# Routing choices moved ahead of the attention sums, with other stages, places and pauses, in a gated cross-attention and mixture-of-experts kernel

## The chip, the core and the metric

The kernel runs on one core of a Trainium2 chip. The metric is the device time of one execution in microseconds (us); lower is better. The engines of a core are named as in the profile: PE (TensorE), DVE (VectorE), ACT (ScalarE), POOL (GpSimd) and SP (SyncE). Each works through its own list of instructions in order, and they wait for each other on semaphores.

## The reference

The inputs are 4096 tokens (64 sequences of 64) of 128 numbers and a context of 64 x 64 tokens of 64 numbers. There are 8 experts with weights of 128 x 512 and 512 x 128.

```python
x = x + tanh(g_xattn) * attention(layernorm(x), ctx, ctx)   # per sequence, one head, softmax over 64 keys
h = layernorm(x)                                            # 4096 x 128
route = sigmoid(h @ Wr + br)                                # 4096 x 8
best = argmax(route, axis=1)                                # the first of equal ones
y = gelu(h @ W1[best]) @ W2[best]                           # one expert for each token
x = x + tanh(g_ffn) * max(route, axis=1) * y
```

## The kernel before, in words

**Attention.** The 4096 tokens are 32 tiles of 128 tokens, worked on in 8 groups of 4 (`GT`, `NG`). A loop over `k` runs on PE, ACT and DVE alike, each with its own written-out order. For group `k`, PE makes scores (`scores`, bank_s), values, the projection of the next group, the transposes of the probabilities, and the weighted sums (`attend`, banks_o). DVE takes the row maxima (`row_maxima`), ACT the exponentials (`exp_scores`). DVE adds the sums of group `k - 1` to x (`sums`, `residual`), takes its mean and variance (`stats2_of`, `aggregate2`, `variance2`), and POOL raises the variance to -1/2 (`rstd2`).

**Routing.** For group `k - 2`, DVE scales the logits, ACT takes their tanh (`tanh_logits`, ahead of the group's exponentials), and DVE chooses the expert in eight dependent steps (`choose`, interleaved with the statistics by `choose_and_stats`, after the row maxima). PE then turns the choice into a running count for each expert (`prefix`, which stands ahead of `attend` in PE's order), DVE makes a row number of it (`place_of_group`, `place_rows`), and POOL scatters the rows of the group into a buffer in DRAM, one region for each expert, by an indirect DMA for each tile of 128 tokens (`scatter_rows`). POOL writes a pause between two scatters, a memset of 400 columns (`pause`).

**Tiles.** The regions are read back in 39 tiles of 128 rows, each of one expert, in four stages (`STAGES`): 5 tiles once 3 groups are scattered, 4 more after 4 groups, 8 more after 6, and the last 22 after all 8. DVE works out for each stage which rows and which expert a tile has (`copy_counts` to `shift_last_tiles`, tiny operations of one partition, each linked to the one before). SP waits for the table of the stage (`table_ready`) and for the scatters (`scattered`), loads the places into registers (L312) and starts the loads (L315). For each tile DVE normalises (`normalise_tile`), PE transposes, DVE copies (`copy_transposed`), PE multiplies up (`up`), ACT applies gelu, PE multiplies down (`down`), DVE adds (`residual2`), and POOL scatters the result into the output (`scatter_tile`), with a pause after each. POOL's list holds all 32 row scatters ahead of the 39 result scatters.

The last two groups' routing is done among the first tiles, between `residual2(0)` and `residual2(8)` on DVE. PE's order is kept `lead(j)` = 3, later 2, tiles ahead of `down(j)`. Where PE would stand still, `keep_busy` has it multiply the identity.

Of the kernel before, what the change touches and what calls it, by code (L numbers as in the profile page):

```python
# [5 lines left out]
P = 128  # L6
# [8 lines left out]
GT = 4  # L15
# [16 lines left out]
def attention_moe(nc, x, ctx_in, g_xattn, g_ffn, Wq, bq, Wk, bk, Wv, bv, Wr, br, W1, W2, out):  # L32
# [16 lines left out]
    STAGES = [(NG - 5, 5), (NG - 4, 9), (NG - 2, 17), (NG, FFN_TILES)]  # L49
# [4 lines left out]
    BATCHES = [(0, 0, 5), (1, 5, 4), (2, 9, 4), (2, 13, 4), (3, 17, 6), (3, 23, 6), (3, 29, 5), (3, 34, 5)]  # L54
# [4 lines left out]
    RSTD2_AT = {2: 2, 5: 3, 8: 4, 11: 5, 14: 6, 18: 7}  # L59
# [14 lines left out]
    with ExitStack() as stack:  # L74
# [6 lines left out]
        def bank(name, n=1):  # L81
# [6 lines left out]
        wk_sb = sb("wk_sb", [KA, D])  # L88
# [3 lines left out]
        bq_row = sb("bq_row", [1, P])  # L92
# [8 lines left out]
        ones_b = sb("ones_b", [P, P], BF16)  # L101
        minus_half = sb("minus_half", [P, GT])
# [33 lines left out]
        route = sb("route", [P, GT, E])  # L136
# [69 lines left out]
        warm_ps = bank_s[:, 0:P]  # L206
# [9 lines left out]
            sem("expert_w_in"))  # L216
        ident_ready, centring_ready, zeroed, ctx_ones, consts_ready, ids_ready, table_consts = (
# [24 lines left out]
        scaled_done, logits_ready, routing, onehot_ready, place_done, placed = (  # L242
            sem("scaled_done"), sem("logits_ready"), sem("routing"), sem("onehot_ready"),
            sem("place_done"), sem("placed"))
        ROUTING = 7
# [23 lines left out]
        def column(g, c):  # L269
            return rows[:, group(g), E + c:E + c + 1]  # L270

# [15 lines left out]
        def _(sp):  # L287
# [22 lines left out]

            def load_tiles(first, n):
                sp.reg_load(at_regs[0:n], tile_at[0:1, first:first + n])  # L312
# [15 lines left out]
        def _(pool):  # L328
# [35 lines left out]
            def normalise(g):  # L364
                pool.wait_ge(rstd1_ready, g + 1)
                after(pool, xnT_done, g - NORMED)
                for t in range(*norm_split(g)):
                    at = g * GT + t
                    nc.gpsimd.tensor_scalar(xn[g % NORMED][:, t, :], x_of(g, t), no_shift[:], mv1[:, at, 2:3],  # L369
                                            ALU.add, ALU.mult).then_inc(xn_ready_pool, 1)  # L370
# [28 lines left out]
            normalise(5)  # L399
# [22 lines left out]
            def pause():  # L422
# [4 lines left out]
                nc.gpsimd.memset(unused[:], 0.0).then_inc(paused, 1)  # L427
# [10 lines left out]
            for at in range(NG * GT):  # L438
# [6 lines left out]
                if at in RSTD2_AT:  # L445
                    rstd2(RSTD2_AT[at])
                else:
                    pause()
            for j in range(FFN_TILES):
                scatter_tile(j)  # L450
                if j < FFN_TILES - 1:
                    pause()

        @block.scalar
        def _(act):
            act.dma_start(wk_sb[0:KD, :], Wk).then_inc(fold_w_in, 16)
            act.dma_start(wk_sb[KD:KA, :], bk.rearrange("(a d) -> a d", a=1)).then_inc(fold_w_in, 16)
            act.dma_start(bq_row[:], bq.rearrange("(a d) -> a d", a=1)).then_inc(fold_w_in, 16)
# [81 lines left out]
            normalise(0)  # L540
            act.wait_ge(gates_spread, 1)
            nc.scalar.activation(tanh_gates[:], gates_ps, ACT.Tanh).then_inc(gates_ready, 1)
            copy_xnT(0)
# [4 lines left out]
            for k in range(NG):  # L548
                if live(k - 2):
                    tanh_logits(k - 2)  # L550
# [736 lines left out]
```

## Time and profile before

| | |
|---|---|
| median of 3 runs | 154.2 us (152.91 to 155.43) |
| the profiled execution's own time | 152.51 us |
| its span, first to last instruction | 150.7 us |
| busy in the span | PE 131.6, POOL 125.5, DVE 99.5, ACT 77.5 us |
| first tile transposed on PE | 58.45 us |
| first and last result scatter begin on POOL | 86.93 and 148.11 us |

The profiled execution is one execution on the chip, taken by the hardware profiler; its rows are in microseconds from the first instruction of the program. In a row, L433 is line 433 of the kernel; x4 is the number of instructions in the row; what stands in brackets is the idle time of the engine just ahead and what ended it. A busy PE isn't PE at its peak. An engine that isn't on the path that sets the end may stand idle at no cost.

### The profile page before, as it was taken

How to read it: one execution, taken by the hardware profiler on the slowest of the kernel's cores; microseconds unless marked ns; L12 is line 12 of the kernel's file. 1: busy time of each engine (PE TensorE's matmuls, PEld its weight loads, DVE VectorE, ACT ScalarE, POOL GpSimd, SP SyncE). 2: the span in 40 equal slices, each digit the busy share in tenths (PEclk: the TensorE clock that was granted, in tenths of full speed). 3: DMA queues.
4: the chain of work that ended last, by engine and by line, in shares of the span. 5: the costliest groups of instructions: out<-in, count | busy, mean ns of one | idle time of the engine just before them, and what ended most of it. 6: DMA issues, size and time to landing. Idle time of an engine off the chain costs nothing.

```text
span 150.7 us, 4240 instructions
## 1 busy us (share of the span) xinstructions
PE 131.6 (87%) x1225; PEld 117.5 (78%) x1225; DVE 99.5 (66%) x542; ACT 77.5 (51%) x174; POOL 125.5 (83%) x209
## 2 busy tenths in 40 slices
PE   5999989988988795969749999979889999989980
PEld 5777856865756694869739999879779999979970
DVE  0799999879898987887629955353646454546330
ACT  0666397677475446561622364455165565545310
POOL 6649996789879678868989989989899899899875
PEclk9999999999999959999995999999999999999999
DMA  4999999921111051311144115454311110110000
GB/s 121 233 267 278 324 330 293 281 72 41 37 36 40 20 126 36 85 45 55 39 110 127 39 57 138 111 136 111 105 47 35 40 38 18 57 35 35 33 5 0
DMA packets 20080, 15.20 MB, mean 101 GB/s; under 512 B 6606, under 2 KB 16978, under 8 KB 20058
## 3 DMA queue, kind: packets, MB, share of 16 engines
q1 hardware_dynamic: 17328, 10.59, 27.0%
q0 software_dynamic: 2272, 4.27, 8.4%
q8 instruction: 11, 0.18, 0.5%
q10 hardware_dynamic: 458, 0.08, 0.3%
q14 instruction: 11, 0.09, 0.2%
HBM read 10.12 MB, written 5.26 MB: 102 GB/s over the span
## 4 chain that ended last, share of the span: by engine, by line
POOL 41%; issue 19%; PE 18%; DVE 10%; DMA 3%; ACTq 2%; SPq 2%; ACT 2%; POOLq 0%; DVEq 0%
POOL out_dram L433 18%; POOL unused L427 9%; PE banks_o L1172 7%; POOL scratch L408 4%; POOL xn L369 3%; POOL rows L404 3%; POOL mv L362 3%; PE banks_v L1163 2%; DMA scratch<-rows,row_at 2%; PE bank_s L1081 1%; PE bank_q L1163 1%; DVE rows L677 1%; DVE stats L690 1%; SPq L312 1%; PE bank_p L1163 1%
## 5 line engine op out<-in xcount | busy, mean ns | idle before, releaser
L1172 PE MATMUL banks_o<-w_sb,hT 128*128 x312 | 43.0, 283 | 2.1 <-issue 2.1
L1172 PEld LDWEIGHTS banks_o<-w_sb,hT 128*128 128x128 f32 x312 | 39.3, 198 | 2.7 <-issue 2.6
L408 POOL DMA_INDIRECT scratch<-rows,row_at x32 | 31.5, 985 | 5.7 <-issue 5.2
L905 DVE SCALAR_TENSOR_TENSOR tok<-banks_o,tok 128x128 f32<-128x128 f32 x39 | 13.6, 350 | 31.0 <-PE banks_o L1172 23.0
L427 POOL MEMSET unused<- 128x400 f32 x64 | 29.3, 457 | 0.1
L480 ACT COPY w_now<-w_sb 128x512 f32 x39 | 23.7, 612 | 4.7 <-issue 2.4
L433 POOL DMA_INDIRECT out_dram<-tok,token_at x22 | 21.5, 977 | 4.3 <-issue 4.3
L894 DVE TENSOR_SCALAR tokn<-tok 128x128 f32<-128x128 f32 x39 | 19.7, 505 | 2.3 <-DMA tok<-scratch 2.3
L1163 PE MATMUL banks_v<-toknT,w_now 128*128 128x128 f32 x160 | 21.1, 275 | 0.0
L1163 PEld LDWEIGHTS banks_v<-toknT,w_now 128*128 128x128 f32 x160 | 19.4, 192 | 0.0
L537 ACT ACTIVATE hT<-banks_v 128x512 f32<-128x512 f32 x20 | 11.9, 597 | 14.5 <-PE banks_v L1163 10.3
L433 POOL DMA_INDIRECT out_dram<-tok x17 | 16.6, 979 | 2.9 <-issue 2.7
L1155 PE MATMUL bank_x<-ident,tokn 128*128 128x128 f32 x39 | 11.1, 286 | 6.1 <-DVE tokn L894 4.3
L404 POOL TENSOR_TENSOR rows<-rows,minus_half 128x4 f32<-128x4 f32 x8 | 8.3, 1037 | 5.2 <-DVE rows L742 5.1
L901 DVE COPY toknT<-bank_x 128x128 f32<-128x128 f32 x39 | 10.9, 280 | 2.5 <-PE bank_x L1155 2.5
L362 POOL TENSOR_TENSOR mv<-mv,minus_half 128x4 f32<-128x4 f32 x8 | 8.1, 1018 | 4.2 <-DVE mv L595 4.2
L1155 PEld LDWEIGHTS bank_x<-ident,tokn 128*128 128x128 f32 x39 | 5.5, 142 | 7.7 <-DVE tokn L894 6.0
L524 ACT ACTIVATE probs<-bank_s,minus_max 128x64 f32<-128x64 f32 x32 | 7.4, 314 | 7.5 <-DVE minus_max L641 7.0
L537 ACT ACTIVATE hT<-bank_q 128x512 f32<-128x512 f32 x10 | 5.9, 593 | 10.0 <-PE bank_q L1163 10.0
L677 DVE SCALAR_TENSOR_TENSOR rows<-banks_o,inv_sum,x_all 128x136 f32<-128x136 f32 x32 | 11.0, 352 | 0.0
L1163 PE MATMUL bank_q<-toknT,w_now 128*128 128x128 f32 x80 | 11.0, 282 | 0.0
L537 ACT ACTIVATE hT<-bank_p 128x512 f32<-128x512 f32 x9 | 5.4, 597 | 9.9 <-PE bank_p L1163 6.4
(162 smaller groups left out, 262.2 us busy)
## 6 DMA issues: line engine op xcount, KB each, us to landing
tok<-scratch SPq DMA_DIRECT2D x39, 66.0 KB, 2.3
x_all<-in_x_dram SPq DMA_DIRECT2D x8, 256.0 KB, 4.5
w_sb<-in_L_ffn_W_dram SPq DMA_DIRECT2D x1, 2048.0 KB
ctx<-in_ctx_dram SPq DMA_DIRECT2D x8, 128.0 KB, 4.2
scratch<-pad_rows SPq DMA_DIRECT2D x1, 528.0 KB
scratch<-rows,row_at POOLq DMA_INDIRECT x32
out_dram<-tok,token_at POOLq DMA_INDIRECT x22
out_dram<-tok POOLq DMA_INDIRECT x17
```

The costliest lines, as they stand in the source:

```text
L362: nc.gpsimd.tensor_tensor(rstd, var, minus_half[:].unsqueeze(2), ALU.pow).then_inc(rstd1_ready, 1)
L404: nc.gpsimd.tensor_tensor(column(g, RSTD), column(g, RSTD), minus_half[:].unsqueeze(2), ALU.pow).then_inc(rstd2_ready, 1)
L408: nc.gpsimd.indirect_dma_start(out=scratch, out_offset=bass.IndirectOffsetOnAxis(ap=row_at[:, g * GT + t:g * GT + t + 1], axis=0), in_=row ...
L427: nc.gpsimd.memset(unused[:], 0.0).then_inc(paused, 1)
L433: nc.gpsimd.indirect_dma_start(out=out_tok, out_offset=bass.IndirectOffsetOnAxis(ap=at, axis=0), in_=tok[j][:, 0:D], in_offset=None, bound ...
L480: nc.scalar.copy(w1_now[j % DEEP][:], w1_sb[:, bass.ds(w_at[j], F)]).then_inc(w1_copied, 1)
L537: nc.scalar.activation(hT[j % DEEP][:], h_ps[j % DEEP], ACT.Gelu).then_inc(gelu_done, 1)
L894: nc.vector.tensor_scalar(tokn[j % 2][:], tok[j][:, 0:D], tok[j][:, MEAN:RSTD], tok[j][:, RSTD:SCALE], ALU.subtract, ALU.mult).then_inc(to ...
L905: nc.vector.scalar_tensor_tensor(out=tok[j][:, 0:D], in0=y_ps[j % 2], scalar=tok[j][:, SCALE:TOKEN], in1=tok[j][:, 0:D], op0=ALU.mult, op1 ...
L1155: nc.tensor.transpose(tT_ps, tokn[j % 2][:], ident[:]).then_inc(toknT_done, 1)
L1163: last = nc.tensor.matmul(h_ps[j % DEEP][:, c * P:(c + 1) * P], w1_now[j % DEEP][:, c * P:(c + 1) * P], toknT[j % DEEP][:], start=True, st ...
L1172: last = nc.tensor.matmul(y_ps[j % 2], hT[j % DEEP][:, c * P:(c + 1) * P], w2_sb[:, bass.ds(w_at[j] + c * D, D)], start=(c == 0), stop=(c ...
```

## The change

- **Stages:** 5 tiles after 3 groups as before, then 8 more after 5 groups, 8 more after 7, and the last 18 after all 8; the batches in which registers are loaded follow that.
- **Choice:** the separate sigmoid step (`route`) is dropped, since tanh has the same order; seven steps are left. From `k` = 5 on the loop handles the choice of group `k - 3` instead of `k - 2`, interleaved with the sums and ahead of the row maxima. Groups 0 and 1 have written-out orders. Group 5 is chosen after the loop, groups 6 and 7 among tiles 0 and 1.
- **PE:** `prefix` stands behind `project_values` instead of ahead of `attend`; scores wait for neither places nor counts any more; the idle-time multiplications are of a 512-column bf16 tile (`filler`), 2 to 8 at a time, and stand at other points, also among the first tiles.
- **ACT:** `tanh_logits` stands behind the copies of a group instead of ahead of its exponentials.
- **POOL:** `rstd2(0)`, `rstd2(1)` and the square roots and normalisations of group 7 change places, so that the first row scatter comes earlier in the list and three of these pieces take the place of pauses. Pauses stay 400 columns between rows and become 300 between results; after the last 8 results there is none.
- **SP:** the registers of a stage's first batch are loaded ahead of the wait for the scatters, not behind it.
- **DVE at the start:** the statistics of groups 6 and 7 come a group later, and the weights are folded in another order. The bias row of the queries rides on the transpose of the keys' weights.

```diff
-    STAGES = [(NG - 5, 5), (NG - 4, 9), (NG - 2, 17), (NG, FFN_TILES)]
+    STAGES = [(NG - 5, 5), (NG - 3, 13), (NG - 1, 21), (NG, FFN_TILES)]
...
-    BATCHES = [(0, 0, 5), (1, 5, 4), (2, 9, 4), (2, 13, 4), (3, 17, 6), (3, 23, 6), (3, 29, 5), (3, 34, 5)]
+    BATCHES = [(0, 0, 5), (1, 5, 4), (1, 9, 4), (2, 13, 4), (2, 17, 4), (3, 21, 6), (3, 27, 6), (3, 33, 6)]
...
-    RSTD2_AT = {2: 2, 5: 3, 8: 4, 11: 5, 14: 6, 18: 7}
+    RSTD2_AT = {0: 1, 3: 2, 6: 3, 9: 4, 12: 5, 15: 6, 19: 7}
+
+    RSTD1_AT, NORM_AT = 2, {4: 0, 5: 1}
+
+    PAUSED = FFN_TILES - 8
...
-        pf_ps = [bank_s[:, c:c + GT * E].rearrange("p (t e) -> p t e", t=GT) for c in (GT * S, GT * (S + E))]
-        cnt_ps = [bank_s[:, c:c + E] for c in range(GT * (S + 2 * E), GT * (S + 3 * E), E)]
-        wT_ps, wkT_ps, bq_ps = bank_p[:, 0:D], bank_p[:, D:D + KA + 1], bank_p[:, D + KA:D + KA + 1]
+
+
+        pf_ps = [b[:, GT * S:GT * (S + E)].rearrange("p (t e) -> p t e", t=GT) for b in (bank_p, bank_s)]
+        cnt_ps = [b[:, c:c + E] for b, c in ((banks_o[:, 0, :], 2 * VW), (banks_o[:, 0, :], 2 * VW + E),
+                                             (bank_s, GT * (S + E)), (bank_s, GT * (S + E) + E))]
...
+            def read_places(first, n):
+                sp.reg_load(at_regs[0:n], tile_at[0:1, first:first + n])
...
-                sp.wait_ge(scattered[s], 16 * GT * STAGE_OF_GROUP.count(s))
-                if s == LAST_STAGE:
-                    sp.wait_ge(guards_written, 16)
                 for stage, first, n in BATCHES:
                     if stage == s:
+                        read_places(first, n)
+                        if first == STAGE_TILES[s][0]:
+                            sp.wait_ge(scattered[s], 16 * GT * STAGE_OF_GROUP.count(s))
+                            if s == LAST_STAGE:
+                                sp.wait_ge(guards_written, 16)
                         load_tiles(first, n)
...
+            rstd2(0)
+            normalise(5)
             rstd1(6)
-            rstd2(0)
             normalise(6)
-            rstd1(7)
-            normalise(7)
-            rstd2(1)
...
-            def pause():
+            def pause(columns):
...
+                elif at == RSTD1_AT:
+                    rstd1(NG - 1)
+                elif at in NORM_AT:
+                    normalise_one(NG - 1, NORM_AT[at])
                 else:
-                    pause()
+                    pause(400)
             for j in range(FFN_TILES):
                 scatter_tile(j)
-                if j < FFN_TILES - 1:
-                    pause()
+                if j < PAUSED:
+                    pause(300)
...
-                if live(k - 2):
-                    tanh_logits(k - 2)
...
+                    if k == 3:
+                        tanh_logits(1)
...
+                if k == 1:
+                    tanh_logits(0)
                 if live(k + 3):
                     normalise(k + 3)
+                if k > 3:
+                    tanh_logits(k - 2)
...
-            tanh_logits(NG - 2)
             for j in range(FFN_TILES):
                 gelu(j)
+                if j == 1:
+                    tanh_logits(NG - 2)
+                if j == 3:
+                    tanh_logits(NG - 1)
                 if j + DEEP < FFN_TILES:
                     copy_w1(j + DEEP)
-                if j == 3:
-                    tanh_logits(NG - 1)
...
-                    nc.vector.tensor_scalar(route[:], tanh_half[c % 2][:], 0.5, 0.5, ALU.mult, ALU.add).then_inc(routing, 1)
+                    nc.vector.tensor_reduce(route_max[:], tanh_half[c % 2][:], AX.X, ALU.max).then_inc(routing, 1)
...
+                c = k - 3 if k > 4 else -1
+                choose(c, 0)
+                sums(k - 1)
+                choose(c, 1)
+                route_x(k)
+                sums_ready(k - 1)
+                choose(c, 2)
+                residual(k - 1, 0)
+                choose(c, 3)
+                residual(k - 1, 1)
+                choose(c, 4)
+                if k == 4:
+                    place_of_group(1)
+                    place_rows(1)
+                row_maxima(k)
+                choose(c, 5)
+                residual(k - 1, 2)
+                if k == NG - 2:
+                    copy_counts(0)
+                residual_last(k - 1)
+                if k == 3:
+                    scale_logits(1)
+                choose(c, 6)
+                stats2_of(k - 1, 0)
...
+                if k > 4:
+                    place_of_group(c)
+                stats2_of(k - 1, 2)
+                if k > 4:
+                    place_rows(c)
...
+            choose(NG - 3, 0)
+            residual(NG - 1, 2)
+            choose(NG - 3, 1)
...
+                if j == 1:
+
+                    count_tiles(2)
+                    scale_logits(NG - 1)
+                    count_left(2)
+                    bias_logits(NG - 1)
+                    sum_tiles(2)
+                    choose(NG - 1, 0)
+                    pass_experts(2)
+                    choose(NG - 1, 1)
+                    normalise_tile(5)
+                    choose(NG - 1, 2)
+                    move_rows(2)
...
+                    move_rows(1)
+                    choose(NG - 2, 0)
+                    choose(NG - 2, 1)
+                    place_tiles(1)
+                    choose(NG - 2, 2)
+                    choose(NG - 2, 3)
+                    choose(NG - 2, 4)
+                    choose(NG - 2, 5)
+                    choose(NG - 2, 6)
+                    take_tiles(1)
...
+                    choose(NG - 1, 3)
+                    choose(NG - 1, 4)
+                    choose(NG - 1, 5)
+                    choose(NG - 1, 6)
                     place_tiles(2)
+                    take_tiles(2)
                 if j == 2:
-                    scale_logits(NG - 1)
-                    bias_logits(NG - 1)
+                    place_of_group(NG - 1)
...
-                after(pe, place_done, g - 3)
-                if g - 2 in STAGE_AT:
-                    pe.wait_ge(counts_copied, STAGE_AT[g - 2] + 1)
...
+                if k == 2:
+                    prefix(0)
+                if k > 4:
+                    prefix(k - 3)
...
-                if live(k - 2):
-                    if k - 1 in STAGE_AT:
-                        count_groups(STAGE_AT[k - 1])
-                    prefix(k - 2)
+                    keep_busy(2, bank_x)
...
+            keep_busy(2, bank_p)
             transpose_tile(2)
             up(1)
+            prefix(NG - 3)
...
-                if j == 4:
-                    pe.wait_ge(placed, NG - 1)
-                    count_groups(LAST_STAGE)
-                    prefix(NG - 1)
+                if j == 1:
+
+                    up(4)
+                    keep_busy(4, bank_x)
+                    transpose_tile(5)
+                    continue
                 for n in range(j + lead(j), j + 1 + lead(j + 1)):
                     transpose_tile(n + 1)
                     up(n)
                 if j == 0:
+                    pe.wait_ge(toknT_copied, 5)
+                    keep_busy(4, bank_x)
                     pe.wait_ge(placed, NG - 2)
+                    count_groups(LAST_STAGE - 1)
+                    prefix(NG - 2)
+                if j == 2:
+                    pe.wait_ge(placed, NG - 1)
                     pe.wait_ge(counts_copied, LAST_STAGE)
-                    prefix(NG - 2)
+                    count_groups(LAST_STAGE)
+                    prefix(NG - 1)
```

## Rows read from the trace of the kernel before

**Rows 1.** The page, busy time of each engine.

```profile
PE 131.6 (87%) x1225; PEld 117.5 (78%) x1225; DVE 99.5 (66%) x542; ACT 77.5 (51%) x174; POOL 125.5 (83%) x209
```

**Rows 2.** The chain that ended last, its end (start, duration, what).

```profile
134.79 0.98 POOL out_dram L433
...
148.11 0.98 POOL out_dram L433
```

**Rows 3.** Tile phase, two engine operations by line and by tile (min/median/max ns).

```profile
L905 DVE SCALAR_TENSOR_TENSOR tok<-banks_o,tok x39: 329/351/386, 65.8 to 146.4; 128x128 f32<-128x128 f32 x39
...
L894 DVE TENSOR_SCALAR tokn<-tok x39: 305/481/764, 58.1 to 140.3; 128x128 f32<-128x128 f32 x39
```

**Rows 4.** Timeline of PE (start, duration, operation, idle ahead).

```profile
50.14 0.19 PE L1132 MATMUL bank_s<-onehot,before 128*128 128x32 bf16 x1 [1.01 <-DVE so_far L723]
...
58.45 0.33 PE L1155 MATMUL bank_x<-ident,tokn 128*128 128x128 f32 x1 [0.82 <-DVE tokn L894]
...
78.98 0.33 PE L1155 MATMUL bank_x<-ident,tokn 128*128 128x128 f32 x1 [2.25 <-DVE tokn L894]
...
83.47 0.27 PE L1155 MATMUL bank_x<-ident,tokn 128*128 128x128 f32 x1
...
85.36 0.27 PE L1155 MATMUL bank_x<-ident,tokn 128*128 128x128 f32 x1
...
141.49 0.27 PE L1155 MATMUL bank_x<-ident,tokn 128*128 128x128 f32 x1
```

**Rows 5.** Busy time by stretch: PE, PEld, DVE, ACT, POOL; PEclk; DMA.

```profile
51.40:57.60 6.20, 6.20 (x66) 5.86 (x65) 5.35 (x42) 3.04 (x8) 5.00 (x7) 0.72 0.35 89
...
79.00:83.50 4.50, 4.50 (x26) 4.50 (x27) 4.09 (x23) 1.10 (x2) 4.14 (x6) 0.62 0.46 118
83.50:146.40 62.90, 60.07 (x521) 58.55 (x518) 32.05 (x119) 31.16 (x56) 55.63 (x79) 1.00 0.22 62
```

**Rows 6.** The chain that ended last, around the loads of tile 9.

```profile
57.88 2.35 DMA scratch<-rows,row_at
...
75.15 0.88 SPq L312
...
76.22 1.58 DMA tok<-scratch
```

**Rows 7.** Groups by line and form (count, busy, mean ns, idle ahead, releaser).

```profile
L427 POOL MEMSET unused<- 128x400 f32 x64 | 29.3, 457 | 0.1
...
L404 POOL TENSOR_TENSOR rows<-rows,minus_half 128x4 f32<-128x4 f32 x8 | 8.3, 1037 | 5.2 <-DVE rows L742 5.1
...
L587 DVE BATCH_NORM_STATS2 stats<-x_all 128x6 f32<-128x128 f32 x32 | 6.9, 278 | 3.7 <-DMA x_all<-in_x_dram 3.6
...
L1100 PE MATMUL bank_p<-ident,probs 128*128 128x128 f32 x16 | 3.3, 290 | 1.0 <-issue 0.7 <-ACT probs L524 0.3
...
L1132 PE MATMUL bank_s<-onehot,before 128*128 128x32 bf16 x8 | 1.5, 182 | 1.8 <-DVE so_far L723 1.8
...
L1126 PE MATMUL bank_s<-so_far,ones_b 128*128 128x8 bf16 x4 | 0.7, 174 | 1.9 <-DVE so_far L723 0.9 <-issue 0.9
...
L329 POOL MEMSET ident<- 128x128 f32 x1 | 0.2, 204 | 0.3 <-POOLq L1276 0.3
```

**Rows 8.** Timeline of DVE: end of the loop, two steps of a choice.

```profile
58.00 0.17 DVE L673 RECIPROCAL inv_sum<-banks_o 128x4 f32<-128x4 f32 x1
...
72.67 0.19 DVE L705 TENSOR_REDUCE route_max<-route 128x4 f32<-128x32 f32 x1
72.89 0.19 DVE L707 TENSOR_TENSOR is_max<-route,route_max 128x32 f32<-128x32 f32 x1
```

**Rows 9.** Timeline of POOL: first row scatter, first two result scatters.

```profile
27.98 1.19 POOL L408 DMA_INDIRECT scratch<-rows,row_at  x1 [0.31 <-POOL rows L404]
...
86.93 1.00 POOL L433 DMA_INDIRECT out_dram<-tok  x1 [0.17 <-issue]
...
88.55 0.98 POOL L433 DMA_INDIRECT out_dram<-tok  x1 [0.17 <-issue]
```

More of the change, by code:

```diff
@@ L426, in pause @@
                 pauses[0] += 1
-                nc.gpsimd.memset(unused[:], 0.0).then_inc(paused, 1)
+                nc.gpsimd.memset(unused[:, 0:columns], 0.0).then_inc(paused, 1)
             def scatter_tile(j):
@@ L906, in residual2 @@
                                                in1=tok[j][:, 0:D], op0=ALU.mult, op1=ALU.add).then_inc(y_added, 1)
+            nc.vector.memset(filler[:], 1.0).then_inc(filler_ready, 1)
             layer_stats1(0)
@@ L936, in _ @@
-                if k == NG - 2:
-                    move_rows(0)
-                if k == NG - 1:
-                    count_left(1)
-                row_maxima(k)
+                if k == 1:
+                    sums(0)
+                    route_x(1)
+                    sums_ready(0)
+                    residual(0, 0)
+                    residual(0, 1)
+                    row_maxima(1)
+                    residual(0, 2)
+                    residual_last(0)
+                    choose_and_stats(-1, 0)
+                    layer_stats1(6, then_variance=False)
+                    scale_logits(0)
+                    variance1(6)
+                    bias_logits(0)
+                    continue
@@ new lines, in _ @@
+                if k == 2:
+                    sums(1)
+                    choose(0, 0)
+                    row_maxima(2)
+                    choose(0, 1)
+                    route_x(2)
+                    choose(0, 2)
+                    sums_ready(1)
+                    residual(1, 0)
+                    choose(0, 3)
+                    residual(1, 1)
+                    choose(0, 4)
+                    residual(1, 2)
+                    choose(0, 5)
+                    place_of_group(0)
+                    residual_last(1)
+                    place_rows(0)
+                    choose(0, 6)
+                    for t in range(GT):
+                        stats2_of(1, t)
+                    for t in range(GT):
+                        aggregate2(1, t)
+                    variance2(1)
+                    layer_stats1(7)
+                    continue
@@ new lines, in _ @@
+                aggregate2(k - 1, 0)
+                aggregate2(k - 1, 1)
+                if k == 3:
+                    choose(1, 1)
+                if k > 3:
+                    scale_logits(k - 2)
+                aggregate2(k - 1, 2)
+                aggregate2(k - 1, 3)
+                if k == 3:
+                    choose(1, 2)
+                    choose(1, 3)
+                if k > 3:
+                    bias_logits(k - 2)
+                variance2(k - 1)
+                if k == 3:
+                    choose(1, 4)
+                    choose(1, 5)
+                    choose(1, 6)
@@ L985, in _ @@
+            residual(NG - 1, 2)
+            choose(NG - 3, 1)
+            residual_last(NG - 1)
+            choose(NG - 3, 2)
             copy_transposed(1)
+            choose(NG - 3, 3)
             normalise_tile(2)
-            residual(NG - 1, 2)
-            residual_last(NG - 1)
+            choose(NG - 3, 4)
+            stats2_of(NG - 1, 0)
+            choose(NG - 3, 5)
+            stats2_of(NG - 1, 1)
+            choose(NG - 3, 6)
+            stats2_of(NG - 1, 2)
+            copy_counts(1)
@@ L1036, in _, with keep_busy @@
         def _(pe):
-            def keep_busy(n, at=warm_ps):
+            def keep_busy(n, at):
                 for _ in range(n):
-                    nc.tensor.matmul(at, ident[:], ident[:], start=True, stop=True)
+                    nc.tensor.matmul(at, filler[:, 0:P], filler[:], start=True, stop=True)
             def xn_of(g, t):
```

251 lines of the change are left out of this document (125 added, 126 removed).

## The prediction

> **What bounds the kernel now.** I read the shares first: PE 87% and POOL 83% of the span, DVE 66% [rows 1]. Two engines near full, so shares alone don't decide. Next the chain that ended last, backwards: its end is POOL, one result scatter after another up to the one at 148.11 us [rows 2]. The first result scatter begins at 86.93 [rows 9], though tile 0's result was there at 65.8 [rows 3]: POOL still had row scatters in front of it. From there the 38 steps to the last take (148.11 - 86.93) / 38 = 1.61 us each. The reader is to see that the last result is ready at 146.4 + 0.35 [rows 3], so its scatter could begin at about 146.9 (with the 0.17 us that one needs behind its wait [rows 9]). POOL is thus only 1.2 us late at the end, and a faster POOL alone buys 1.2 us. Behind it stands PE.
>
> So I read PE's timeline. From tile 10's transpose at 83.47 to tile 38's at 141.49, 28 steps of 2.07 us; a step without a wait is 1.89 (83.47 to 85.36) [rows 4]. In that stretch the clock is full and PE is busy 60.07 of 62.90 us [rows 5]: it is the floor of the tile phase. What can be won lies ahead of it. The first transpose is at 58.45, tile 9's only at 78.98 after 2.25 us of waiting [rows 4]: 9 tiles in 20.5 us, where 9 x 1.89 = 17 would do. The chain explains the wait: rows land 2.35 us after their scatter begins, SP then loads registers for 0.88 us, the load itself follows at 76.22 [rows 6]. Then come 1.7 us lost to the clock: 4.50 us at a mean of 0.62 of full speed [rows 5].
>
> So the end is set by when PE can begin the unbroken run of tiles, and how many are left then.
>
> **The change part by part.**
>
> *Attention loop.* PE waits ahead of the count in the loop: 1.8 us (L1132) plus the 0.9 us of L1126 put down to issue (the other 0.9 is among the tiles); ahead of the transposes of the probabilities 1.0 us (L1100) [rows 7]. The largest is 1.01 us at 50.14 [rows 4]. The count moved behind the values has its choice a group earlier, and the exponentials no longer stand behind a tanh; I count all 3.7 us as gone. Against it: the statistics of group 7 (4 x 0.28 us and the steps after, about 1.4 [rows 7]) move into group 2 on DVE, and the choice stands ahead of the row maxima: five steps of about 0.1 us of issue where residuals lie between, 0.22 where each waits for the last (72.67 to 72.89 [rows 8]), so 0.5 to 1.1 a group in three groups, of which PE's own scores and values hide most. I set these costs against the clock that is won: 51.4 to 57.6 ran at 0.72 [rows 5], 0.28 x 6.2 = 1.7 us. Net 3.7 us, bounds 1 and 5.4. DVE's end of the loop goes from 58.00 [rows 8] to 54.3.
>
> *That clock.* In the rows it fell after PE had waited and was full in dense stretches [rows 4, 5]. The Trainium skill, "TensorE: Matmul & The Clock Gate", Part 1, states that the throttled clock is the default and activity releases it; the trace agrees, and by it the wider filler multiplications keep the stretch full. Without that the sum would be up to 1.7 us longer.
>
> *Among the first tiles.* From 58.00 DVE needed 7.8 us to the first result at 65.8 [rows 3, 8]. After: some 12 more tiny operations (counts and table of stage 1, places of group 5) at 0.1, less three linked ones (0.5) and some waiting between dependent steps, since the choice is now interleaved: 8.2, bounds 7.4 and 9.4. First result 62.5. To the table of stage 1 on DVE: a residual, a copy, two choices, four linked steps, 1.3 us: 63.8.
>
> *Tile 5.* It now needs 5 groups scattered, not 4. Row scatter 0 began at 27.98, just behind a square root of 1.04 us on POOL's list and its wait [rows 7, 9]. That root now stands behind scatter 0, so 1.2 us earlier at least; the count's move ahead of PE's projection and transposes may give 2.7; I take 2.0: 26.0. A step with pause is 1.60, one with a root instead of the pause 1.60 - 0.46 + 1.04 = 2.2 [rows 7, 9]. Scatter 19 begins after 12 of the one and 7 of the other, 34.6 us: 60.6, plus waits for variances (5.1 us before in all [rows 7]; I take 1, bounds 0 and 5): 61.6; landed 2.35 later [rows 6]: 63.9. So table and rows come together. SP's register load is ahead of the scatter wait but behind the table: 63.8 + 0.9 + 0.2 = 65.0 for the first load; landing takes about 2.2, as the wait from 76.22 to tile 9's transpose at 78.98 less a normalisation shows [rows 4, 6]: 67.3. DVE has by then gone through the rest of group 6's choice and half of the table of stage 2, some 3.5 us from 63.8, so also 67.3. With a normalisation (0.3 to 0.76, [rows 3]) tile 5 is transposed at 68.0; bounds 66 (DVE ahead of the load) and 72.
>
> The place registers ahead of the wait are worth about 1.0 us only where scatters end last, as at 75.15 [rows 6]; here the two tie, and I count nothing, at most 1.0.
>
> *The run of tiles.* Stage 2 (group 6, scatter 27) and stage 3 (scatter 31) are needed for tiles 13 and 21. 24 pauses or normalisations and 8 roots give 56.0 us for all 32 row scatters: POOL is through at 26.0 + 56.0 + 1 = 83.0, before 86.93. Tile 13 would be transposed at 68 + 8 x 2.07 = 84.6, tile 21 at 101: nothing waits. So from 68.0: 33 steps of 2.07 = 68.3 to tile 38, then 4.9 to the last result (141.49 to 146.4 [rows 3, 4]), and 0.5 for group 7's choice, which now lies between tiles 5 and 8: the last result begins at 141.7. Against 146.4 that is 4.7 us.
>
> *Pauses.* A memset of 400 columns takes 0.457 us, one of 128 columns 0.204 [rows 7], so 300 columns 0.364 by the slope, 0.09 less. 31 steps of 1.51 from 83.0 end at 129.8; the last eight, without pause, cost between 0.98 + 0.17 = 1.15 and 1.60 (no row shows two scatters without one): scatter 38 could begin at 137.9 to 141.0. Its result is there at 142.1. POOL's 1.2 us of lateness is gone, the pause itself no longer counts.
>
> A normalisation takes 0.305 to 0.764 us, median 0.481 [rows 3]: often it is held up. The Trainium skill, "SBUF — State Buffer", Who interferes with whom, says that DVE and POOL share a port pair that one holds for a whole instruction, which would speak against denser scatters; by it the worst case is 0.76 for each. DVE is busy only 32 of 62.9 us there [rows 5], so the sum stays.
>
> *Rest.* Start-up: weights folded in another order, a dropped bias matmul, fillers: no row prices the new order; within -0.5 and +0.5, taken as 0. The dropped sigmoid step is in the choice above.
>
> Sum: 4.7 + 1.2 = 5.9 us; 152.51 - 5.9 = 146.6 on the profiled execution's scale (span 150.7 - 5.9 = 144.8, plus 1.8 around it). The median of the runs is 154.2, 1.7 above the profiled one: **148.3**.
>
> **The rivals.** (1) *The loop gives little, and the choices pile up among the first tiles.* DVE has its operations to do either way; it was busy 5.35 of the 6.2 us of the last group [rows 5]. If the loop wins only 1 us and the first tiles lose 1.2, tile 5 comes at 71.9, the end moves by 0.8 + 1.2 = 2.0 us: 152.2. For it: DVE's share in that stretch. Against: PE's waits, which are for those very choices.
>
> (2) *More than forecast.* Tile 5 at 66.0 and no cost of group 7's choice: 2.5 us less, 145.8; with less waiting in the run (28 x 0.18 = 5 us of waits were in it) 144.5.
>
> (3) *Slower: the choice ahead of the row maxima becomes the loop's bound.* It delays the exponentials, these the transposes of the probabilities, and PE has nothing to put in between. Price 1.1 us in each of groups 5 to 7 with no wait removed, 1.4 for the moved statistics, then 1.6 more among the first tiles, and 1.7 for a clock that falls at tile 5's wait: 58.00 becomes 62.7, the first result 72.5, tile 5 comes at 78, ten later than forecast, and the last result at 151.7 + 1.7, against 146.4; 7.0 - 1.2 = 5.8 us slower, 160.0. It decides from 73.9 for tile 5, where the 5.9 us are used up. Against: PE's scores, values and projection cover some 2.5 us of it in each group.
>
> (4) *It doesn't do what it says: POOL keeps the end.* If pauses were not what spaces scatters, a step stays 1.61 us: 83.0 + 38 x 1.61 = 144.2 instead of 142.1, so 150.4.
>
> **How the numbers follow.** Forecast (145.5 to 150.9) 0.60, rival 2 0.12, rival 4 0.05, rival 1 0.15, rival 3 0.08. The predicted time is the forecast's, 148.3. The range leaves out the slow rival and the best of rival 2: 144.6 to 152.8. A difference of 2% (3.1 us) is about what a measurement of this kernel can tell from none: faster lies below 151.1, slower above 157.3. Faster: 0.60 + 0.12 + 0.05 + a little of rival 1 = 0.79; same 0.15; slower 0.06.
>
> **What would show it.** PE's rows of the count in the loop without idle time; DVE's last sums near 54.3; tile 5's transpose near 68 and no PE wait over 1 us after it; granted clock full past the loop; row scatters through near 83; the last result scatter directly behind the last residual, not behind a pause. The prediction is wrong if tile 5 comes after 72, if the loop is no shorter, or if tile 13 or 21 waits for scatters.

## The result, and the profile after

The changed kernel takes 158.67 us (median of 10 runs, 157.05 to 160.5), the kernel before 154.63 beside it: a ratio of 1.035, 95% interval 1.029 to 1.041. It is slower; 148.3 was forecast. The profiled execution took 159.72 us, with a span of 157.9. Its mean granted clock was 0.953, against 0.983 in the profile of the control below (the same kernel once more), so where the clock matters I use that second profile.

The page first: shares, clock by slices, and the chain that ended last. POOL has gone from 83% to 75% [rows 1], and that chain, POOL's before [rows 2], is now PE's, with 4% put down to an unknown releaser.

```profile
PE 137.6 (87%) x1208; PEld 117.0 (74%) x1211; DVE 95.4 (60%) x532; ACT 77.9 (49%) x174; POOL 118.7 (75%) x198
...
PEclk9999999999999999995999995569999999999998
...
PE 50%; DVE 9%; issue 6%; another core or an unknown queue 4%; POOL 1%; DVEq 0%; POOLq 0%
```

The two operations of the tile phase, one line each: the adding of a tile's result (L937, `residual2`, called the residual below) and its normalisation (L926). Against [rows 3] the first result is 2.7 us earlier, the last 7.5 us later.

```profile
L937 DVE SCALAR_TENSOR_TENSOR tok<-banks_o,tok x39: 329/351/353, 63.1 to 153.9; 128x128 f32<-128x128 f32 x39
...
L926 DVE TENSOR_SCALAR tokn<-tok x39: 303/339/780, 55.7 to 147.8; 128x128 f32<-128x128 f32 x39
```

PE's timeline: tiles 0, 5, 10, 11, 16 and 38 transposed (L1292), and tile 2's multiplication down. Against [rows 4] tile 10 is still 0.5 us ahead; by tile 16, 23.01 us later, PE has lost more than 10: six steps of 3.84 us. After that they are 1.96.

```profile
56.04 0.33 PE L1292 MATMUL bank_x<-ident,tokn 128*128 128x128 f32 x1 [0.28 <-DVE tokn L926]
...
69.62 0.33 PE L1292 MATMUL bank_x<-ident,tokn 128*128 128x128 f32 x1 [0.70 <-issue]
71.16 1.98 PE L1309 MATMUL banks_o<-w_sb,hT 128*128 x8 [1.21 <-issue]
...
82.92 0.27 PE L1292 MATMUL bank_x<-ident,tokn 128*128 128x128 f32 x1
...
85.49 0.33 PE L1292 MATMUL bank_x<-ident,tokn 128*128 128x128 f32 x1 [0.51 <-issue]
...
105.93 0.27 PE L1292 MATMUL bank_x<-ident,tokn 128*128 128x128 f32 x1
...
149.00 0.27 PE L1292 MATMUL bank_x<-ident,tokn 128*128 128x128 f32 x1
```

Busy time by stretch, in the columns of [rows 5]: the loop's last group, the slow stretch, the rest.

```profile
50.35:56.00 5.65, 4.49 (x56) 2.91 (x55) 5.42 (x37) 3.67 (x10) 4.99 (x7) 1.00 0.44 104
84.00:106.00 22.00, 16.05 (x95) 14.53 (x95) 5.96 (x18) 6.70 (x12) 17.74 (x27) 0.77 0.43 111
106.00:153.00 47.00, 46.92 (x412) 46.16 (x411) 20.39 (x88) 24.55 (x45) 29.89 (x42) 1.00 0.09 28
```

From 84 to 106 all engines but POOL are short of work. DVE's timeline shows what it waits for: PE's results (L937). Where a bracket says "remote", the profile names no releaser; in the kernel a residual waits for PE's multiplication down alone. The other two rows are the end of the loop [rows 8] and the table of stage 1.

```profile
55.91 0.16 DVE L704 RECIPROCAL inv_sum<-banks_o 128x4 f32<-128x4 f32 x1
...
64.45 0.16 DVE L864 TENSOR_TENSOR tile_at<-moved_rows,first_row 1x8 int32<-1x8 f32 x1
...
87.30 0.35 DVE L937 SCALAR_TENSOR_TENSOR tok<-banks_o,tok 128x128 f32<-128x128 f32 x1 [1.86 <-remote]
...
91.87 0.35 DVE L937 SCALAR_TENSOR_TENSOR tok<-banks_o,tok 128x128 f32<-128x128 f32 x1 [3.40 <-PE banks_o L1309]
...
97.16 0.35 DVE L937 SCALAR_TENSOR_TENSOR tok<-banks_o,tok 128x128 f32<-128x128 f32 x1 [4.16 <-remote]
```

POOL meanwhile works off the results that have piled up, 1.51 us from start to start (mean of the first eight steps). Its first row scatter, and the first two result scatters [rows 9]:

```profile
26.02 1.19 POOL L425 DMA_INDIRECT scratch<-rows,row_at  x1 [1.80 <-DVE row_at L689]
...
84.39 1.00 POOL L448 DMA_INDIRECT out_dram<-tok  x1 [0.17 <-issue]
85.35 0.40 POOL L442 MEMSET unused<- 128x300 f32 x1
85.91 0.99 POOL L448 DMA_INDIRECT out_dram<-tok  x1 [0.16 <-issue]
```

The groups of the loop's transposes of the probabilities and of the running count, to be read against [rows 7]:

```profile
L1232 PE MATMUL bank_p<-ident,probs 128*128 128x128 f32 x16 | 3.2, 284 | 2.4 <-DVE place_of L684 1.4 <-issue 0.6 <-ACT probs L543 0.5
...
L1269 PE MATMUL bank_p<-onehot,before 128*128 128x32 bf16 x5 | 0.9, 189 | 0.8 <-DVE onehot L749 0.7 <-issue 0.2
```

### The profile page after: what moved, and what is told of

Read it like the earlier page. It is cut to its first block, busy times and chain, and to the rows that moved or that the text cites. A ratio compares the mean times of both kernels' runs of the same rounds, so it can differ in the third digit from the quotient of the medians.

```text
span 157.9 us, 4192 instructions
## 1 busy us (share of the span) xinstructions
PE 137.6 (87%) x1208; PEld 117.0 (74%) x1211; DVE 95.4 (60%) x532; ACT 77.9 (49%) x174; POOL 118.7 (75%) x198
## 4 chain that ended last, share of the span: by engine, by line
PE 50%; DVE 9%; issue 6%; another core or an unknown queue 4%; POOL 1%; DVEq 0%; POOLq 0%
PE banks_o L1309 23%; PE banks_v L1300 12%; PE bank_p L1300 5%; PE bank_q L1300 5%; PE bank_x L1292 3%; DVE rows L708 2%; DVE tokn L926 2%; DVE stats L721 1%; PE bank_x L1172 1%; DVE toknT L933 1%; POOL out_dram L448 1%; DVE rows L724 0%; DVE tok L937 0%; DVE rows L775 0%
## 5 line engine op out<-in xcount | busy, mean ns | idle before, releaser
L1309 PE MATMUL banks_o<-w_sb,hT 128*128 x312 | 45.2, 292 | 4.0 <-issue 3.8
L1309 PEld LDWEIGHTS banks_o<-w_sb,hT 128*128 128x128 f32 x312 | 40.8, 204 | 5.7 <-issue 5.6
L937 DVE SCALAR_TENSOR_TENSOR tok<-banks_o,tok 128x128 f32<-128x128 f32 x39 | 13.6, 350 | 46.2 <-PE banks_o L1309 36.3
L448 POOL DMA_INDIRECT out_dram<-tok x21 | 20.7, 984 | 10.2 <-issue 5.3
L448 POOL DMA_INDIRECT out_dram<-tok,token_at x18 | 17.7, 983 | 12.3 <-issue 6.2
L1300 PE MATMUL banks_v<-toknT,w_now 128*128 128x128 f32 x160 | 23.6, 296 | 0.0
L1300 PEld LDWEIGHTS banks_v<-toknT,w_now 128*128 128x128 f32 x160 | 22.0, 213 | 0.0
L442 POOL MEMSET unused<- 128x300 f32 (+1 forms) x53 | 21.8, 411 | 0.0
L926 DVE TENSOR_SCALAR tokn<-tok 128x128 f32<-128x128 f32 x39 | 15.9, 408 | 0.0
L1292 PE MATMUL bank_x<-ident,tokn 128*128 128x128 f32 x39 | 11.6, 297 | 4.7 <-issue 3.1
L1292 PEld LDWEIGHTS bank_x<-ident,tokn 128*128 128x128 f32 x39 | 5.8, 148 | 7.1 <-issue 5.2
L1300 PEld LDWEIGHTS bank_q<-toknT,w_now 128*128 128x128 f32 x80 | 9.7, 192 | 0.1
```

The lines of the kernel that those rows point to most:

```text
L442: nc.gpsimd.memset(unused[:, 0:columns], 0.0).then_inc(paused, 1)
L448: nc.gpsimd.indirect_dma_start(out=out_tok, out_offset=bass.IndirectOffsetOnAxis(ap=at, axis=0), in_=tok[j][:, 0:D], in_offset=None, bound ...
L926: nc.vector.tensor_scalar(tokn[j % 2][:], tok[j][:, 0:D], tok[j][:, MEAN:RSTD], tok[j][:, RSTD:SCALE], ALU.subtract, ALU.mult).then_inc(to ...
L937: nc.vector.scalar_tensor_tensor(out=tok[j][:, 0:D], in0=y_ps[j % 2], scalar=tok[j][:, SCALE:TOKEN], in1=tok[j][:, 0:D], op0=ALU.mult, op1 ...
L1292: nc.tensor.transpose(tT_ps, tokn[j % 2][:], ident[:]).then_inc(toknT_done, 1)
L1300: last = nc.tensor.matmul(h_ps[j % DEEP][:, c * P:(c + 1) * P], w1_now[j % DEEP][:, c * P:(c + 1) * P], toknT[j % DEEP][:], start=True, st ...
```

## The experiments

Theories for the slow stretch: the fillers and the clock; ACT's queue; the burst of 21 loads (83.5 to 99.3); the result scatters. Each ratio is to the kernel before on the same chip, with its 95% interval.

**The changed kernel once more.**

> The changed kernel once more, unchanged, for a second profile. In its first profile tiles 7 to 11 took 3.1 to 5.3 us each (residuals at 84.19, 87.30, 91.87, 97.16, 100.98), against 1.9 to 2.5 in the kernel before. If that stretch belongs to the kernel, it is here again at about the same tiles, and the time is 157 to 160 us. If it belongs to that one execution, the profile shows steps near 2 us there, while the loss of some 4 us against the kernel before has to show elsewhere.

156.15 us, 1.018 (1.004 to 1.031): on this chip the loss is smaller, but the stretch is there again, now at full clock: residuals at 84.52, 88.30, 91.30, 95.09, 98.92 and 101.94. The clock doesn't make it. This run is the control of those that follow. Its window:

```profile
84.00:106.00 22.00, 16.09 (x125) 14.24 (x124) 7.10 (x22) 8.62 (x16) 18.73 (x28) 1.00 0.39 108
```

**Without the fillers among the first tiles.**

```diff
-            keep_busy(2, bank_p)
...
-            keep_busy(2, bank_p)
...
-                    keep_busy(4, bank_x)
...
-                    keep_busy(4, bank_x)
```

> The changed kernel without the 12 filler multiplications that it has among the first tiles (2 + 2 ahead of tiles 1 and 2, 4 behind tile 0's result, 4 ahead of tile 5's transpose). Theory 'the fillers cost': dense fillers ahead of the wait for tile 5 bring the clock down or simply stand in the way; without them the slow stretch goes and the time falls to about 150 us. Theory 'the queues': the fillers stand in waits and cost nothing; 157 to 160 us. Theory 'the fillers pay': without them the clock falls earlier and longer, 161 us or more.

157.28 us, 1.023 (1.007 to 1.040), 1.1 us above the control beside it: nothing that these runs can tell. The stretch is there too, with 130 matmuls from 84 to 106 (125 in the control). The fillers aren't the cause.

**ACT's copies later.**

```diff
-                if j + DEEP < FFN_TILES:
-                    copy_w1(j + DEEP)
+                for m in (() if j == 1 else (j + 3,) if j < 5 and j else (8, 9) if j == 5 else (j + DEEP,)):
+                    if m < FFN_TILES:
+                        copy_w1(m)
```

> The changed kernel with ACT's copies of the weights of tiles 5 to 8 one place later, so that the gelu of tiles 2 to 4 does not stand behind the copy for tile 5, which waits for the table of stage 1. Theory 'ACT's queue': gelu 2 began at 66.35 though its sums were done at 62.2; moved ahead, residual 2 comes at about 69 instead of 73.2, PE does not stand still there, the clock does not fall at 71.3, and 2 to 4 us are won (154 to 156). Theory 'tile 5 sets it': PE waits for tile 5 anyway, tile 5's transpose stays near 69.6 and the time stays within 1 us.

156.82 us, 1.019 (1.004 to 1.034). ACT's timeline shows the gelu of tile 2 ahead of the waiting copy, 3.5 us earlier than in the profile after; residual 2 still begins at 73.1, since PE's list has tile 5 ahead of it. As 'tile 5 sets it' had it, the wait removed wasn't the last one:

```profile
62.81 0.58 ACT L556 ACTIVATE hT<-banks_v 128x512 f32<-128x512 f32 x1
66.37 0.62 ACT L499 COPY w_now<-w_sb 128x512 f32 x1 [2.98 <-issue]
```

**Loads one for each tile.**

```diff
                     at = sp.snap(r, min_val=0, max_val=E * REGION - P)
+                    if first >= STAGE_TILES[2][0]:
+                        after(sp, y_added, first + u - 8)
```

> The changed kernel with the loads of tiles 13 to 38 held back until the result of the tile 8 before is added, so that they come one for each tile instead of 21 in a burst from 83.5 to 99.3. Theory 'the burst': transfers collide with the scatters and with what PE needs, and tiles 7 to 11 are slow for that; spaced, the steps are near 2 us and the time falls to 148 to 151. Any other theory: the stretch stays and the time is 157 to 160.

156.23 us, 1.013 (0.996 to 1.030). From 84 to 106 the DMA engines are busy 0.24 instead of 0.39, yet the stretch stays: residuals 9 to 12 at 87.06, 90.10, 93.13 and 96.10. The burst isn't the cause.

**Four lengths of the pause.** Only the columns between results change (`pause(300)` to 400, 600, 100); in the kernel before, the new pauses alone. The backlog is what POOL still has to scatter when its first result scatter begins.

```diff
                 if j < PAUSED:
-                    pause(300)
+                    pause(400)
```

> The changed kernel with the pauses between results at 400 columns again (still none after the last 8). Theory 'scatters hold PE up': PE's steps of 3.0 to 5 us between 84 and 105 are there because POOL then works off its backlog of results one each 1.53 us with nothing in between; at 1.62 us a step of PE is near the 2.1 to 2.3 us of the kernel before, and the time falls by 3 to 6 us, to 150 to 153. Theory 'something else in the order of the tiles': the pause does nothing to PE, POOL's backlog lasts 2 to 3 us longer, the time is the same within 1 us (155 to 157).

> The changed kernel with pauses of 600 columns between results: a step of POOL is 1.85 us instead of 1.53. Theory 'scatters hold PE up': PE's steps in the stretch from 84 to 105 come down to 1.9 to 2.1 us, but POOL then keeps the end, 84 + 30 x 1.85 + 8 x 1.2 = 149 for the last scatter, some 151 in all. Theory 'something else': the slow stretch stays and the last result is there at 150 as now, 156 to 158 in all.

> The changed kernel with pauses of 100 columns between results, a step of POOL of 1.3 us. Theory 'scatters hold PE up': the backlog is worked off sooner, but while it lasts PE's steps are longer than the 3.0 to 5 us that 300 columns give; the total is the same or up to 4 us worse. Theory 'something else': PE keeps its steps, 155 to 157.

> The kernel before with the new pauses alone: 400 columns between rows, 300 between results, none after the last 8. Theory 'scatters hold PE up': PE's steps of 2.07 us behind 87 become 3 or more while POOL works off its backlog, and the kernel before gets slower by 2 to 6 us. Theory 'something else': POOL's 1.2 us of lateness at the end goes and nothing else, 1 us faster (153).

| kernel, columns | POOL's step in the backlog (mean of the first eight), us | PE matmuls from 84 to 106 | first and last residual | time, us | ratio |
|---|---|---|---|---|---|
| changed, 100 | 1.35 | 95 | 62.6, 153.0 | 160.13 | 1.046 (1.035 to 1.058) |
| changed, 300 (control) | 1.51 | 125 | 63.4, 150.0 | 156.15 | 1.018 (1.004 to 1.031) |
| changed, 400 | 1.60 | 169 | 64.1, 147.0 | 152.33 | 0.990 (0.984 to 0.996) |
| changed, 600 | 1.77 | 185 | 63.1, 146.4 | 153.14 | 1.004 (0.999 to 1.009) |
| before, 400 (unchanged) | 1.60 | 183 | 65.8, 146.4 | 153.63 | |
| before, 300 | 1.51 | 110 | 66.2, 154.0 | 161.49 | 1.055 (1.042 to 1.069) |

The denser the scatters, the less PE gets done, in both kernels. (The granted clock from 84 to 106 was 1.00, except 0.77 in the changed kernel with 100 columns and 0.82 in the kernel before with 300; the control had 1.00 and still did only 125.) The pauses alone make the kernel before slower than the changed one. "Something else" is refuted, and the misses were in size: before with 300 lost 7.9 us, not 2 to 6, and 600 columns took 153.14 us, not some 151.

With 100 columns it is plainest what PE's trouble is. PE's timeline, then ACT's, then DVE's:

```profile
83.98 1.06 PE L1300 MATMUL banks_v<-toknT,w_now 128*128 128x128 f32 x8
85.25 1.15 PE L1309 MATMUL banks_o<-w_sb,hT 128*128 x8 [0.20 <-issue]
89.00 0.33 PE L1292 MATMUL bank_x<-ident,tokn 128*128 128x128 f32 x1 [2.60 <-DVE tokn L926]
89.16 1.06 PE L1300 MATMUL bank_p<-toknT,w_now 128*128 128x128 f32 x8
94.77 2.07 PE L1309 MATMUL banks_o<-w_sb,hT 128*128 x8 [4.54 <-issue]
```

```profile
94.04 0.60 ACT L556 ACTIVATE hT<-banks_v 128x512 f32<-128x512 f32 x1 [7.73 <-remote]
...
97.15 0.60 ACT L556 ACTIVATE hT<-bank_p 128x512 f32<-128x512 f32 x1 [2.01 <-remote]
```

```profile
97.03 0.35 DVE L937 SCALAR_TENSOR_TENSOR tok<-banks_o,tok 128x128 f32<-128x128 f32 x1 [8.09 <-PE banks_o L1309]
```

Tile 10's products are on record by 85.0, its gelu starts at 94.04; tile 9's down by 86.4, its residual starts at 97.03. PE then waits for that very gelu (4.54 us). The order behind it shows that the waiting engines were told late: between residual 9's product and gelu 11's, PE has a transpose and eight multiplications to do, 1 us, but the two start 0.12 us apart. DVE itself answers promptly: it normalises tile 12 from 88.45 to 88.94, and PE transposes it at 89.00. The Trainium skill, "Perfetto Trace Analysis", Tensor Engine Instruction, says that a matmul's end in a trace is estimated, so the rows alone don't date the completion; the order does, and the trace agrees.

```profile
88.45 0.49 DVE L926 TENSOR_SCALAR tokn<-tok 128x128 f32<-128x128 f32 x1
```

The end of the kernel with 600 columns is the same in small. Its last eight scatters have no pause and come 1.29 us apart (POOL's timeline). PE's last multiplication is over by 143.9, with nothing queued behind it; DVE gets its result at 146.41:

```profile
144.34 0.98 POOL L448 DMA_INDIRECT out_dram<-tok,token_at  x1 [0.30 <-issue]
145.62 0.98 POOL L448 DMA_INDIRECT out_dram<-tok,token_at  x1 [0.30 <-issue]
```

```profile
142.74 1.15 PE L1309 MATMUL banks_o<-w_sb,hT 128*128 x8 [0.20 <-issue]
```

```profile
146.41 0.35 DVE L937 SCALAR_TENSOR_TENSOR tok<-banks_o,tok 128x128 f32<-128x128 f32 x1 [2.48 <-remote]
```

The row scatters can do it as well. In the same profile, while these still come 1.58 us apart, tile 8's products are on record by 79.4 and its gelu starts at 81.16:

```profile
78.30 1.06 PE L1300 MATMUL bank_q<-toknT,w_now 128*128 128x128 f32 x8
```

```profile
81.16 0.60 ACT L556 ACTIVATE hT<-bank_q 128x512 f32<-128x512 f32 x1 [2.03 <-remote]
```

**What in a scatter does it.** Three kernels on the one with 100 columns: a memset as long as the scatter in its place, while SP writes the results of tiles 0 to 31 by plain transfers; half the columns; half the rows.

```diff
-                nc.gpsimd.indirect_dma_start(
...
+                pause(980)
```
```diff
-                    out=out_tok, out_offset=bass.IndirectOffsetOnAxis(ap=at, axis=0),
-                    in_=tok[j][:, 0:D], in_offset=None, ...
+                    out=out_half, out_offset=bass.IndirectOffsetOnAxis(ap=at, axis=0),
+                    in_=tok[j][:, 0:D // 2], in_offset=None, ...
```
```diff
-                    out=out_tok, out_offset=bass.IndirectOffsetOnAxis(ap=at, axis=0),
-                    in_=tok[j][:, 0:D], in_offset=None, ...
+                    out=out_tok, out_offset=bass.IndirectOffsetOnAxis(ap=at[0:P // 2, :], axis=0),
+                    in_=tok[j][0:P // 2, 0:D], in_offset=None, ...
```

> The changed kernel with 100 columns of pause (160.13 us), each result scatter replaced on POOL by a memset of 980 columns, about 1.0 us, as long as the scatter was; the results of tiles 0 to 31 are written by SP in plain transfers behind its loads, in the order of the tiles and not of the tokens (that part is left out). Theory 'the scatter itself': POOL's making of the indirect transfer holds PE's completions up; without it the steps of tiles 8 to 12 are near 1.9 us, not 3 to 10, and the time is 146 to 150. Theory 'a busy POOL': any POOL instruction at that rhythm does it; the stretch stays and the time is 157 to 161.

> The changed kernel with 100 columns of pause (160.13 us), each result scatter moving 64 of the 128 columns, to other places of the output (half of the result is left out): as many rows, half the bytes. Theory 'descriptors': what holds PE is the making of one descriptor for each row; nothing changes, 158 to 161 us, POOL's scatter still near 0.98 us. Theory 'bytes': the writes themselves collide; the stretch shrinks to half, 152 to 156.

> The changed kernel with 100 columns of pause (160.13 us), each result scatter with 64 of the 128 rows (half of the result is left out). Theory 'descriptors': half of them; if POOL's scatter takes nearly as long as before (0.98 us), PE is held up much less, 147 to 153 us. Theory 'POOL's instruction, whatever its size': the stretch stays, 157 to 161.

With memsets 146.71 us, 0.962 (0.958 to 0.966), the granted clock 1.00 over the whole profiled execution. POOL is no less busy (18.80 us of the window, against 15.23 with scatters of 100 columns' pause), yet PE does 189 matmuls:

```profile
84.00:106.00 22.00, 21.74 (x189) 21.20 (x188) 11.28 (x33) 12.16 (x22) 18.80 (x34) 1.00 0.41 99
```

```profile
L936 DVE SCALAR_TENSOR_TENSOR tok<-banks_o,tok x39: 329/351/352, 62.6 to 142.2; 128x128 f32<-128x128 f32 x39
```

Its last residual begins at 142.2 where it was 153.0, so 11 us of the 13 are PE's; the rest is the tail, since no result scatter comes last. Half the bytes: 159.38 us, 1.045 (1.040 to 1.050), no change. Half the rows: 160.37 us, 1.048 (1.040 to 1.057), no change either; POOL takes nearly as long for 64 rows (904 ns) as for 128 (986 ns, with half the bytes too). These scatters came a little denser, 1.27 us apart against 1.35, so the rows are cleared less strictly than the bytes:

```profile
L448 POOL DMA_INDIRECT out_dram<-tok x21 | 19.0, 904 | 16.3 <-DVE tok L937 11.5 <-issue 4.8
```

So it is the indirect transfer from POOL, at its rhythm: not its bytes, hardly its rows, not a busy POOL, and not plain transfers of the results. Whether POOL's making of the transfer or the queue's carrying it out does it, and by what step that reaches PE's completions, stays open.

**A version that beats both.**

```diff
-                if j < PAUSED:
-                    pause(300)
+                if j < FFN_TILES - 1:
+                    pause(500 if j < 16 else 400)
```

> The changed kernel with pauses of 500 columns behind the first 16 results and 400 behind the others, to the end. With 400 throughout PE's steps between 84 and 106 still were 2.2 us and the last result came at 147.0; with 600 they were 2.0, but POOL kept the end. Theory 'scatters hold PE up, the more the denser': PE's last result at 145.5, POOL at 84.4 + 16 x 1.70 + 22 x 1.61 = 147, the time 151.5 to 152.3, as good as 400 columns or 0.5 us better. Any other theory gives no reason for a gain: 152.3 to 154.

150.52 us, 0.987 (0.982 to 0.991): a gain of 1.3%, small but clear of the noise, and better than expected, with PE's last residual at 142.4 and not 145.5. PE runs through (one line of DVE, the window, tiles 10 and 38 on PE's timeline), and POOL ends last:

```profile
L937 DVE SCALAR_TENSOR_TENSOR tok<-banks_o,tok x39: 329/351/353, 62.8 to 142.4; 128x128 f32<-128x128 f32 x39
```

```profile
84.00:106.00 22.00, 21.89 (x192) 21.37 (x191) 10.77 (x33) 12.88 (x24) 19.77 (x27) 1.00 0.40 104
```

```profile
82.52 0.27 PE L1292 MATMUL bank_x<-ident,tokn 128*128 128x128 f32 x1
...
137.45 0.27 PE L1292 MATMUL bank_x<-ident,tokn 128*128 128x128 f32 x1
```

```profile
146.16 0.98 POOL L448 DMA_INDIRECT out_dram<-tok,token_at  x1 [0.17 <-issue]
```

**Both kernels alike.** The same two edits in the kernel before: pauses of 500 and 400 columns; memsets for result scatters.

> The kernel before with pauses of 500 columns behind the first 16 results and 400 behind the others. Theory 'the rest of the change is worth its gain': its first result scatter begins at 86.9, 2.7 us later than in the changed kernel, so POOL's last is at 86.9 + 16 x 1.70 + 22 x 1.61 = 149.5 against 148.1 without the longer pauses: 0 to 1.5 us slower than the kernel before, 4 us slower than the changed kernel with these pauses. Theory 'the pauses are all of it': it gains what they gave the changed kernel, 2 us, and lands at its time.

> The kernel before with each result scatter replaced on POOL by a memset of 980 columns and the results of tiles 0 to 31 written by SP behind its loads, in the order of the tiles (the order of the tokens is left out), as was done to the changed kernel (146.71 us). Theory 'the rest of the change is worth its gain': PE's 28 steps of 2.07 us become 1.9, the last result comes at 141.5 to 142.5, the time is 149 to 150.5, some 3 to 4 us above the changed kernel's. Theory 'the pauses are all of it': both come to the same time within 1 us.

With the pauses 156.08 us, 1.012 (1.004 to 1.020); the changed kernel with them had 0.987. That is 2.5%, near the 4 us expected. The kernel before lost 1.8 us by them, where 0 to 1.5 was expected; the interval of 0.6 to 3.1 us overlaps that. With memsets 149.45 us, 0.976 (0.967 to 0.985), beside 0.962: 1.4%, last residual at 145.6 against 142.2. So the rest of the change is worth 2 to 4 us. But 145.6 misses the forecast of 141.5 to 142.5: its first residual came at 67.8 (65.8 in [rows 3]). From first to last it took 77.8 us against 80.6 [rows 3]: at 400 columns the kernel before too was held up, by 2.8 us, and 2.5 of them lie behind tile 9's residual, where its result scatters run.

```profile
L904 DVE SCALAR_TENSOR_TENSOR tok<-banks_o,tok x39: 329/350/428, 67.8 to 145.6; 128x128 f32<-128x128 f32 x39
```

## Why the prediction was wrong

**The step that failed** is *Pauses*, and with it *The run of tiles* ("nothing waits"). Pauses were priced as POOL's own time, 0.09 us less each, and no effect on PE. They were what kept PE running: the step of 2.07 us, taken over from [rows 4] as a floor, belonged to POOL's rhythm of 1.60. At 1.51 PE lost 7 us (first to last residual 86.5 us in the control, 79.6 with memsets or with 500 and 400 columns; 82.9 with 400). That made the sign: at 400 columns the changed kernel is 1% faster than the kernel before. POOL's own price was right: 1.51 us a step was forecast and measured, and scatters without a pause came 1.29 us apart, inside the bounds of 1.15 and 1.60.

The hint was in the rows: 28 steps of 2.07 where an unhindered one is 1.89. I took the 5 us of waiting in them for a possible gain (rival 2) instead of asking what ended these waits. With 500 and 400 columns the same 28 steps take 1.96 us each (82.52 to 137.45), so some 3 of the 5 us were the scatters'.

**Row scatters, first residual, POOL's list:** right. First row scatter at 26.02 (26.0), the first result scatter at 84.39 (83.0), first residual at 63.11 (62.5). POOL was no longer last.

**The loop:** right in sign, mis-sized. Its end on DVE is 55.91, a gain of 2.1 and not 3.7. The count waits 0.8 us instead of 1.8 (L1269), but the transposes of the probabilities wait 2.4 instead of 1.0 [rows 7], 1.4 of it for places. The first tiles gave 1.0 back: 7.2 us from there to the first residual, where 8.2 was forecast.

**The clock in the loop:** right; 1.00 in its last group, 0.72 before [rows 5]. That the fillers did it wasn't tried.

**Tile 5:** 69.62, inside the bounds, 1.6 late. After it PE did wait more than 1 us (1.21, put down to issue; in its list the load of the registers of the weights stands there), and the clock fell at 71.3 (in the control at 56.6 already, just behind the loop).

**The sum:** with PE not held up (500 and 400 columns), the last residual begins at 142.4 (forecast 141.7). On the profiled execution's scale the time is then 150.67 and not 146.6: 4.1 us, all POOL's, whose last scatter begins at 146.16 and not 142.1: the longer pauses that keep PE running put POOL last again.

**The rivals:** "slower" had a chance of 0.06. The slow rival gave 160.0 and the time was near it, but that is luck: it rested on another mechanism, and tile 5 came well ahead of its point of decision, 73.9. Rivals 1 and 2 had tile 5 at 71.9 and 66.0; neither fits 69.62. Rival 4 is refuted, since the pauses do space the scatters. That scatters and PE could disturb each other was on no list. I had looked for it between POOL and DVE, by the Trainium skill, "SBUF — State Buffer", Who interferes with whom. That price was small: in the slow stretch three normalisations took 0.67 to 0.78 us, near the worst case named, and three 0.34, while with memsets two took over 1 us and PE lost no step. The same section says that PE and ACT never wait on anyone, in a rule on the ports of SBUF. Here PE's completions came up to 10 us late while POOL scattered; no run shows whether a port is behind that.

## What to carry to other kernels

A delay in a tuned kernel may pay on another engine than the one that executes it: before shortening it, look at the steps of every engine that runs beside it, and ask why they are longer than the shortest one. Indirect transfers from POOL may have to be spaced, here 1.7 us from start to start while the loads ran and 1.6 later; fewer and larger ones weren't tried. Where a chain names an unknown releaser and the producer's row ended long ago, change what runs beside it, not the order of the waits.

## What the runs showed of the hardware

- Result scatters 1.35 us apart held PE's completions back by up to 10 us (86.4 to 97.03); 1.29 apart at the end by 2.5 us; row scatters 1.58 apart by 1.8 us once (79.36 to 81.16); result scatters 1.68 apart cost no step. At 1.60 some were lost before 106 (400 columns throughout) and none behind 111 (500 and 400), so the loads, which run to about 100, may shift the limit; that is not shown, and at 1.51 spacing them didn't help.
- A scatter of 64 rows took POOL 904 ns, one of 128 rows 986, with half the bytes 986.
- While PE's completions were late, DVE's wasn't: at 100 columns tile 12 was normalised from 88.45 to 88.94 and PE transposed it at 89.00.
